# Moving one GpSimd subtraction one chunk earlier in a three-layer interaction network

**Trace summary.** How to read it: one execution, slowest core, us unless ns; L and a number is a source line. 1 busy time by engine, 2 the same in 40 slices (tenths; PEclk the granted TensorE clock), 3 DMA queues, 4 the chain that set the end, 5 groups by cost and what they waited for, 6 DMA issues and landing times.

```text
span 261.6 us, 4157 instructions
## 1 busy us (share of the span) xinstructions
PE 249.3 (95%) x1324; PEld 204.4 (78%) x1324; DVE 204.2 (78%) x222; ACT 214.5 (82%) x239; POOL 231.2 (88%) x129
## 2 busy tenths in 40 slices
PE   0798999999999999999999999999999999999995
PEld 0775778788888888888888888888888888888884
DVE  1067887789887888789987888788897888888892
ACT  0379897988899888998899888998899888788762
POOL 6368999999989998999989998999989998777880
PEclk9999999999999999999999999999999999999999
DMA  5888994789888987685768577785764576600000
GB/s 140 175 202 212 207 233 115 181 196 206 194 202 201 236 197 180 152 194 128 170 146 194 126 176 160 172 201 130 171 149 109 122 176 147 154 3 0 0 0 0
DMA packets 30431, 39.61 MB, mean 151 GB/s; under 512 B 21440, under 2 KB 21904, under 8 KB 30416
## 3 DMA queue, kind: packets, MB, share of 16 engines
q1 hardware_dynamic: 29424, 38.95, 65.0%
q10 hardware_dynamic: 768, 0.46, 0.8%
q0 software_dynamic: 224, 0.01, 0.1%
HBM read 5.85 MB, written 0.00 MB: 22 GB/s over the span
## 4 chain that ended last, share of the span: by engine, by line
PE 82%; POOL 3%; DVE 3%; ACT 2%; issue 1%; DMA 1%; DVEq 0%; SPq 0%; ACTq 0%
PE acc L735 21%; PE acc L736 21%; PE acc L739 20%; PE sums L629 10%; PE acc L730 5%; PE acc L729 5%; POOL z_lo L305 1%; DVE z L516 1%; ACT sums L382 1%; POOL parts L293 1%; DMA stack<-parts 1%; ACT z_hi L381 1%; DVE uv_sum L615 1%; DVE sym L549 0%; PE sums L665 0%
## 5 line engine op out<-in xcount | busy, mean ns | idle before, releaser
L305 POOL TENSOR_TENSOR z_lo<-z,z_hi 128x1024 fp32r<-128x1024 f32 x64 | 154.1, 2412 | 14.0 <-ACT z_hi L388 11.1
L521 DVE TENSOR_TENSOR z_lo<-sums,z_hi 128x1024 fp32r<-128x1024 f32 x64 | 78.1, 1220 | 32.6 <-ACT sums L382 32.6
L735 PE MATMUL acc<-z_hi,w_hi 128*128 128x512 f32 x256 | 99.8, 390 | 0.5 <-DVE w_lo L570 0.5
L736 PE MATMUL acc<-z_hi,w_lo 128*128 128x512 f32 x256 | 99.6, 389 | 0.0
L381 ACT ACTIVATE z_hi<-sums 128x1024 fp32r<-128x1024 f32 x62 | 63.7, 1028 | 26.6 <-DVE z L516 26.5
L516 DVE TENSOR_TENSOR z<-sums,x_rep 128x1024 f32<-128x1024 f32 x64 | 77.9, 1218 | 5.9 <-PE sums L629 3.9
L739 PE MATMUL acc<-z_lo,w_hi 128*128 128x512 f32 x256 | 79.1, 389 | 0.0
L382 ACT ACTIVATE sums<-sums 128x1024 f32<-128x1024 f32 x62 | 63.4, 1023 | 0.0
L735 PEld LDWEIGHTS acc<-z_hi,w_hi 128*128 128x128 f32 x256 | 48.0, 188 | 10.9 <-DVE w_lo L570 0.7
L736 PEld LDWEIGHTS acc<-z_hi,w_lo 128*128 128x128 f32 x256 | 48.1, 188 | 10.0
L739 PEld LDWEIGHTS acc<-z_lo,w_hi 128*128 128x128 f32 x256 | 48.0, 188 | 9.9
(11 more groups left out here) (95 smaller groups left out, 136.1 us busy)
## 6 DMA issues: line engine op xcount, KB each, us to landing
x_rep<-x_all SPq DMA_DIRECT2D x128, 128.0 KB, 2.3
stack<-parts SPq DMA_DIRECT2D x128, 128.0 KB, 2.3
x_all<-x SPq DMA_DIRECT2D x7, 512.0 KB, 4.0
x_all<-W SPq DMA_DIRECT2D x4, 256.0 KB, 6.2
x_all<-x SPq DMA_DIRECT2D x1, 384.0 KB, 8.9
z<-W ACTq DMA_DIRECT2D x1, 256.0 KB, 6.4
x_all<-x SPq DMA_DIRECT2D x1, 128.0 KB, 8.4
rolls_f<-rolls_in ACTq DMA_DIRECT2D x2, 64.0 KB, 8.2
```

Of the source, the lines that this page charges most:

```text
L305: nc.gpsimd.tensor_tensor(z_lo[:, s, t, :], z[:, s, t - AC, :], z_hi[:, s, t, :].bitcast(F32), ALU.subtract).then_inc(LO[t], 1)
L521: nc.vector.tensor_tensor(z_lo[:, s, t, :], flat(sums[:, t, :, :]), z_hi[:, s, t, :].bitcast(F32), ALU.subtract).then_inc(LO[t], 1)
L735: nc.tensor.matmul(out(h), w_hi[:, t, :], cut, start=start, stop=False)
L736: nc.tensor.matmul(out(h), w_lo[:, t, :], cut, start=False, stop=False)
```

**Starting point.**

| | before |
|---|---|
| median of 3 runs (lowest to highest) | 265.15 us (264.46 to 265.18) |
| profiled execution: time, span | 263.68 us, 261.6 us |
| TensorE matmul busy | 249.3 us (95%) |
| GpSimd busy | 231.2 us (88%) |
| ScalarE busy | 214.5 us (82%) |
| VectorE busy | 204.2 us (78%) |
| line 305, low halves of AC and AD, on GpSimd | 64 x 2412 ns |
| line 293, low halves of the squares, on GpSimd | 8 x 2413 ns |

**Task.**

```python
def _cin_layer(W, b, xk, x0):
    return jnp.einsum('ohm,bhd,bmd->bod', W, xk, x0) + b[None, :, None]
h1 = _cin_layer(W1, b1, x0, x0)      # x0: (512, 32, 64)
h2 = _cin_layer(W2, b2, h1, x0)
h3 = _cin_layer(W3, b3, h2, x0)
stacked = jnp.concatenate([h1, h2, h3], axis=1)
pooled = stacked.sum(axis=2)
return pooled @ W_out + b_out        # (512, 1)
```

**Modification.** In the first granule, GpSimd makes the square low part of the second granule after the operations of g = 0 (those for chunk 1), and no longer after those of g = 1 (for chunk 2). Every operation and every wait stays as it is; only the place in GpSimd's order differs.

```diff
@@ -343,7 +343,7 @@
                     low_of(n, s, AC)
                     ad_high(n, s, first and g == 0)
                     low_of(n, s, AD)
-                    if first and g == 1:
+                    if first and g == 0:
                         sq_low(1, 1)
                     if g >= 2 and ahead:
                         (x_low, sq_low)[g - 2](G + 2, slot)
```

**Estimate beforehand.** The prediction took TensorE to bound the kernel where the change acts and almost everywhere behind it. A 0.67 us wait plus 0.11, about 0.8 us, off 265.15 gave 264.35 us; it predicted 264.4 us, between 263.9 and 265.2.

**After the run.** The kernel needs nearly the same time, 0.37% less.

| | before | after |
|---|---|---|
| median of 22 runs each (lowest to highest) | 264.36 us (262.94 to 266.01) | 263.39 us (262.21 to 266.42) |
| ratio after / before, 95% interval | | 0.9963 (0.9945 to 0.9981) |
| span of the profiled execution | 261.6 us | 261.4 us |

The change made the kernel faster by 0.37%, about 0.98 us, with 0.5 to 1.5 us in the interval. The median of the kernel before is 0.79 us lower over these 22 runs than over the first three of them, which stand above.

The account below looks back on a forecast made before the run.

Parts of the forecast that it names:

- A wait of 0.67 us and a roll slower by 0.11: At TensorE's roll for chunk 4, first of the second granule: 0.67 + 0.11, about 0.8 us, leaves the path.
- It would reach the end: On TensorE behind the roll for chunk 4: no later wait before the tail, so about 0.8 us reaches the end.
- The price: GpSimd's chunk 2 low halves end later, AC about 41.64, AD about 45.06 us; margins before TensorE's reads 1.8 and 1.6 us.
- The stack would be there 2.36 us behind the subtraction: Stack transfer for chunk 4's roll: subtraction ends at 39.23 us, stack there at 41.6, over 5 us before the roll.
- If chunk 2's low half of AD came 2.4 us later than reckoned: Slower case: the earlier subtraction runs into moving transfers; TensorE waits 0.8 us more than saved, about 265.9 us; slower 0.07.
- 265.15 - 0.8 = 264.35 us: Whole kernel: the time taken for the kernel before, less the saving at chunk 4's roll; forecast 264.4 us.
- Within 0.3%: Whole kernel: outcome inside the 0.3% bound (0.80 us), chance 0.48, against faster 0.45 and slower 0.07.

**Why the mechanism held and the time was missed.**

The main cause of the outcome is one wait. In the kernel before, TensorE stood still ahead of the roll for chunk 4, because the stack transfer waited for a subtraction that GpSimd made last; from the roll for chunk 3 to the last matmul TensorE took 217.27 us with that wait and 216.47 without it. With GpSimd's order as before, but the transfer fed from data that was ready, the stretch was again 216.47 us. With the new order, but the transfer held back until a later GpSimd operation had ended, the kernel was 1.56% slower than before. So the arrival of the transfer gives the gain, and the 0.35 us of idle time that the new order fills on GpSimd gives none that can be seen.

- *A wait of 0.67 us and a roll slower by 0.11, about 0.8 us, would leave the path.* Right: 0.80 us between the two marks (the first roll for chunk 3 and the last matmul of line 739), with the roll at 0.45 us behind the pair of matmuls ahead of it and 0.62 us long.
- *It would reach the end, since TensorE has no later wait before the tail.* Right. Behind the roll for chunk 4 both traces show steps of 4.08 and 3.17 us from roll to roll (in the kernel before, the first of them is 4.21, as its slower roll ends late), and once that roll's wait is gone the only wait behind 47 us is the 0.5 us of the tail.
- *The price, a later low half in chunk 2, would be hidden by margins of 1.8 and 1.6 us.* Right: in the trace they are 1.9 and about 1.65 us.
- *The stack would be there 2.36 us behind the subtraction, over 5 us early.* The margin was put too high. The subtraction ended at 39.84 us, but SyncE was still issuing the set (38.96 to 42.26 us), so the transfers ended their issue 5.5 us before the roll; with the median of 2.4 us from issue to landing for such transfers in this stretch they were there about 3 us early, by estimate. It made no difference.
- *If chunk 2's low half of AD came 2.4 us later than reckoned, the kernel would take 265.9 us.* This did not happen, as the margin above shows, and the sum was wrong too: 2.4 us over a margin of 1.6 is a wait of 0.8 us, which only cancels the 0.8 us saved, so that the time would stay near 265.15 us.
- *265.15 - 0.8 = 264.35 us, within a range from 263.9.* Wrong, and the failed step is the first number, the time taken for the kernel before. 265.15 was the median of three runs that spread over 0.7 us; over 22 runs that kernel took 264.36 us, and the changed one 263.39 us, below the range. A level that was 0.79 us too high weighed as much as the gain itself, and a lower end 0.5 us under the forecast left no room for it.
- *Within 0.3% was held a little likelier than faster.* It fell the other way: 0.37% faster, with an interval from 0.19 to 0.55% that holds the bound. The trace explains 0.80 us, 0.30%; the 0.17 us above that in the medians lies well inside the interval, and no cause of it was shown.

What the level of a run depends on was seen only in part. In the traces of the two kernels and of the four variants, TensorE's first matmul waits for a weight load issued at the same moment, 0.75 us; this matmul began at 6.23, 6.46, 7.04, 7.75, 7.78 and 8.66 us. One execution can thus start 2.4 us later than another, three times the gain. The span less that first wait is 254.6 us before, 253.6 after and 253.8 with only the transfer made early, an order that the spans (261.6, 261.4, 260.3) don't show. The level goes with the granted clock as well: of the 22 timed runs of the changed kernel, the five with a mean granted clock of 0.993 or less have a median of 264.63 us, and the 17 others one of 263.24 us. How much each of the two spreads the timed runs, and which of them made the first three runs of the kernel before long, was not shown.

**What to carry to other kernels.**

When one engine is packed, look for the one transfer that a late operation of another engine holds up, and ask which operations can pass it without missing their own readers; subtracting the times, with the readers' times beside them, was enough here. A gain of a few tenths of a per cent is read between two marks inside the traces, not from spans, and a forecast in absolute time must carry the spread of the level it starts from. Moving the same small operation to an engine on the way of the next chunk can give the whole gain back.

**What the runs showed of the hardware beyond expectation.**

A short idle time of TensorE can cost more than itself. Behind 0.51 us of idle time in the kernel before, the granted clock stayed at 1.00. In the changed kernel with the last stack transfer held back, 2.40 us of idle time was followed by matmuls at the 1.2 GHz level (granted clock 0.50 from 52 to 54 us), starting 0.43 us apart instead of 0.23, and the step to the next roll took 1.74 us more than 4.08. With GpSimd's subtraction moved one chunk later than in the kernel before, 7.93 us of idle time was followed by a mean clock of 0.62 from 55 to 60 us, and the step to the next roll took 1.8 us more than the 4.21 of the kernel before.

In the kernel that let VectorE make the subtraction, with both operands in SBUF, a GpSimd low half that started inside it was slowed. The subtraction ran from 41.42 us and took 1.76 us; the low half started at 42.18 us and took 3.28 us instead of 2.41:

```profile
42.18 3.28 POOL L305 TENSOR_TENSOR z_lo<-z,z_hi 128x1024 fp32r<-128x1024 f32 x1
```

The Trainium skill, page "SBUF — State Buffer", section "Who interferes with whom", says that a VectorE instruction with two SBUF inputs contends with a GpSimd instruction that reads SBUF, while one with at most one SBUF input, outside the 2-port perf modes, does not. The trace agrees: GpSimd lost 0.87 us, about the 0.93 us by which it had started ahead of VectorE's next operation (43.11 - 42.18), and the many subtractions of VectorE with a PSUM operand left GpSimd's 2.41 us as it was. VectorE's own 1.76 us stand against 1.21 to 1.23 us of its subtractions with one operand in PSUM; whether GpSimd's cast that was running when it started (41.07 to 42.10 us) cost it that time was not shown, as no run makes this subtraction without it.
